# An addition over 90 columns in front of every gather of a graph layer's main loop

### What is the reference?

```python
h = jnp.maximum(_layernorm(x), 0.0)                       # 12500 x 64
edge_in = jnp.concatenate([h[src], h[dst], dist], axis=1)  # 212500 x 129
e = silu(edge_in @ eW1 + eb1)                              # 212500 x 128
e = silu(e @ eW2 + eb2)
agg = segment_sum(e, src, num_segments=12500)
node_in = jnp.concatenate([h, agg], axis=1)
out = x + silu(node_in @ nW1 + nb1) @ nW2 + nb2
```

### What was edited?

A new tile `tick` of 128 x 90 fp32 values is made. In the main loop GpSimd runs, before each gather, an addition of 90 columns of the constant `iof` to itself, written to `tick`. The first addition of a group follows the two waits of the group, in the place of a semaphore increment that did no arithmetic. Each addition waits for the addition before it, by the semaphore `gt` that the additions count up. Nothing reads `tick`.

```diff
+        tick = sb("tick", [P, 90], fp32)
...
                     if u == 0:
                         ge(e, s["z1"], g - 3)
                         e.wait_ge(s_rec[k], i * 16 + 16)
-                        e.sem_inc(s["gt"], 1)
+                    ge(e, s["gt"], i * 16 + (4 * k + u))
+                    e.tensor_tensor(tick[:, :], iof[:, 0:90], iof[:, 0:90], ALU.add).then_inc(s["gt"], 1)
                     e.indirect_dma_start(G[k * U + u], None, q_d,
                                          bass.IndirectOffsetOnAxis(ap=RB[k][:, u, 1:2], axis=0))\
                      .then_inc(s_g[k * U + u], 16)
```

### What does the profiler show before the change?

One profiled execution on the slowest core, in us unless ns is written; L12 is line 12 of the kernel. 1 busy time (PEld: TensorE's weight loads), 2 busy tenths in 40 slices (PEclk: granted clock), 3 DMA queues, 4 the chain that ended last, 5 costly groups with the idle time before them and its releaser, 6 DMA issues.

```text
span 3742.4 us, 87300 instructions
## 1 busy us (share of the span) xinstructions
PE 3084.7 (82%) x24183; PEld 2571.4 (69%) x24184; DVE 2358.1 (63%) x7760; ACT 1867.0 (50%) x4061; POOL 2701.5 (72%) x2778
## 2 busy tenths in 40 slices
PE   5688888888896888888888888888888888887679
PEld 4377767666775777777777777777777777776654
DVE  8787777777774566666666666666666665655441
ACT  0376776776775444444444444444444444444321
POOL 0188888888888777777777777777777777776530
PEclk9787887988886999999999999999999999999889
DMA  2000000000000222222222222222222222225992
GB/s 79 3 15 22 17 15 22 17 15 22 17 12 15 55 54 54 54 54 53 54 54 54 54 53 54 54 53 54 54 54 54 54 54 53 54 53 49 38 77 54
DMA packets 379597, 161.57 MB, mean 43 GB/s; under 512 B 324822, under 2 KB 347670, under 8 KB 379478
## 3 DMA queue, kind: packets, MB, share of 16 engines
q0 software_dynamic: 75008, 126.93, 17.3%
q1 hardware_dynamic: 304310, 32.32, 7.0%
q10 hardware_dynamic: 160, 0.85, 0.1%
HBM read 139.38 MB, written 20.53 MB: 43 GB/s over the span
## 4 chain that ended last, share of the span: by engine, by line
PE 73%; issue 15%; DVE 8%; POOL 3%; SPq 1%; DMA 1%; DVEq 0%; ACT 0%; POOLq 0%
PE bk L886 13%; PE bk L905 13%; PE bk L896 11%; PE bk L884 8%; PE bk L815 8%; PE bk L874 5%; PE bk L894 3%; PE bk L801 2%; PE bk L803 2%; PE bk L802 2%; PE bk L847 1%; POOL rec_d L366 1%; DVE BIG L554 1%; DVE BIG L519 1%; DVE P L459 1%
## 5 line engine op out<-in xcount | busy, mean ns | idle before, releaser
L385 POOL DMA_INDIRECT GA<-q_d,RB x1876 | 1785.8, 952 | 628.6 <-issue 483.3
L693 DVE SCALAR_TENSOR_TENSOR GA<-c_bc,RB,GA 128x128 f32<-128x128 f32 x1876 | 607.2, 348 | 573.2 <-DMA GA<-q_d,RB 570.6
L884 PE MATMUL bk<-identf,GA 128*128 128x128 f32 x1876 | 538.9, 287 | 382.2 <-issue 378.2
L703 DVE TENSOR_TENSOR BIG<-bk,BIG 128x128 f32 x1876 | 546.0, 291 | 369.5 <-issue 176.7
L1061 ACT ACTIVATE ED<-bk,eb1c 128x512 f32<-128x512 f32 x469 | 322.3, 687 | 902.2 <-PE bk L886 900.0
L886 PE MATMUL bk<-OHS,P 128*128 128x128 bf16 x5628 | 746.8, 227 | 0.1
L886 PEld LDWEIGHTS bk<-OHS,P 128*128 x5628 | 541.4, 97 | 116.6 <-issue 0.2
L815 PEld LDWEIGHTS bk<-BIG 128*128 128x128 f32 x3328 | 518.8, 228 | 121.8 <-DVE BIG L554 60.1
L366 POOL DMA_INDIRECT rec_d<-BIG,GA x468 | 521.3, 1114 | 105.8 <-issue 81.3
L884 PEld LDWEIGHTS bk<-identf,GA 128*128 128x128 f32 x1876 | 266.8, 142 | 456.9 <-issue 456.5
L815 PE MATMUL bk<-BIG 128*128 128x72 f32 x3328 | 516.3, 308 | 55.4 <-DVE BIG L554 38.8
(11 more groups left out here) (182 smaller groups left out, 3059.8 us busy)
## 6 DMA issues: line engine op xcount, KB each, us to landing
GA<-q_d,RB POOLq DMA_INDIRECT x1876, 2.5
RB<-rec_d SPq DMA_DIRECT2D x469, 8.0 KB
rec_d<-BIG,GA POOLq DMA_INDIRECT x468
q_d<-QS SPq DMA_DIRECT2D x14, 448.0 KB, 3.3
rec_d<-ED SPq DMA_DIRECT2D x16, 236.0 KB, 10.4
hT_d<-HT SPq DMA_DIRECT2D x14, 224.0 KB, 2.7
P<-hT_d SPq DMA_DIRECT2D x8, 384.0 KB, 9.9
P<-in_x SPq DMA_DIRECT2D x8, 384.0 KB, 9.1
```

The costliest lines, as they stand in the source:

```text
L385: e.indirect_dma_start(G[k * U + u], None, q_d, bass.IndirectOffsetOnAxis(ap=RB[k][:, u, 1:2], axis=0))\
L693: ins = e.scalar_tensor_tensor(out=G[k * U + u], in0=c_bc[:, :], scalar=RB[k][:, u, 2:3].bitcast(fp32), in1=G[k * U + u], op0=ALU.mult, op ...
L703: e.tensor_tensor(AGG[:, ds(v, P)], banks[6 + k % 2][:, u * P:(u + 1) * P], AGG[:, ds(v, P)], ALU.add).then_inc(s["ad"], 1)
L884: e.matmul(z, G[k * U + u], identf[:, :], is_transpose=True, start=True, stop=False)
```

### How fast was the old version?

| | before |
|---|---|
| time, median of 3 runs | 3744.23 us (3741.31 to 3744.67) |
| time of the profiled execution | 3744.19 us |
| its span in the profile | 3742.4 us |
| POOL busy in the span | 2701.5 us (72%) |
| PE busy in the span | 3084.7 us (82%) |
| gathers (line 385) | 1876, mean 952 ns, 1785.8 us busy, 628.6 us idle just before them |
| TensorE's granted clock, 1500 to 3300 us | 1.00 of full speed |

### What did the forecast say?

GpSimd was taken to bound the main loop: 0.95 + 0.05 + 0.28 + 0.18 = 1.46 us a gather, less 1.257, times 1876 gives 380 us, cut to 320; 3744 + 320 = 4064, predicted 4065 us, range 3880 to 4300.

### Faster or slower?

The edit cost 11.1% of the run time.

| | before | after |
|---|---|---|
| time, median of 8 runs each | 3740.79 us | 4157.71 us |
| time of the profiled execution | 3744.19 us | 4152.93 us |
| its span in the profile | 3742.4 us | 4151.1 us |
| POOL busy in the span | 2701.5 us (72%) | 3384.7 us (82%) |
| PE busy in the span | 3084.7 us (82%) | 3209.1 us (77%) |

The kernel became slower: the ratio is 1.1114, 95% interval 1.1097 to 1.1131, which is 417 us. (The two profiled executions differ by 408.7 us: the first gather happened to start 9.8 us earlier in the second, at 1197.3 against 1207.1 us.)

A forecast was written before the change was run, and what follows sets the result against it.

The forecast's parts named there:

- GpSimd's pace: Main loop: GpSimd sets the pace, one gather each 1.257 us, 0.952 us work and 0.305 us gap.
- the gaps that change: Around each gather: the old 0.30 us gap goes, 0.05 us before the addition and 0.18 us after it come.
- the addition: GpSimd, before each gather: 90 columns estimated at 0.28 us, below 0.44 us in proportion to a 128-column comparison.
- Contention with VectorE: Main loop: contention between GpSimd and VectorE would add to the time; no size given.
- the rebate of 60 us: Main-loop gathers: transfers may get a little shorter behind arithmetic, so 320 us is taken of the 380 us sum.
- the way to the other side: Main-loop gathers lose 0.27 us, not 0.11, behind arithmetic: step 1.19 us, kernel near 3615 us; faster given 0.09.
- the number of gathers that pay: Main loop: the added time per step, 0.20 us, was multiplied by all 1876 gathers, giving 380 us.
- 0.8 us to spare in a group: TensorE, between second layer's last product and transposes of the next gathered rows: about 0.8 us of "issue" per group.
- The limit of 4.2 us a group: Main loop: GpSimd's gains count until a group of four gathers, 5.0 us, comes below TensorE's 4.2 us.

### Why was the prediction right?

The prediction was 4065 us, between 3880 and 4300, and the kernel took 4157.71 us against 3740.79 before: the direction and the range held, and the loss was 417 us where 320 had been forecast. Its sum was a gather of 0.95 us, a gap of 0.05, an addition of 0.28 and a gap of 0.18, less the old step from gather to gather of 1.257 us: 0.203 us for each of 1876 gathers, some 380 us, of which it took 60 off.

**The main cause.** GpSimd's work and its small constant gaps already filled the main loop without a remainder, and the additions lengthen its stream. The step from gather to gather grew from 1.257 to 1.495 us, and 0.238 us over the 1750 gathers that GpSimd paces are 417 us. With the same waits and counts but without the arithmetic the kernel took 3736.67 us against 3736.55 before; with one addition per group 3854.7 us; with additions of one column 3939.29 us; with 180 columns 4466.35 us. The steps were 1.257, 1.325, 1.373 and 1.675 us; the excess over 1.257 us, times 1750, is about 0, 119, 203 and 731 us, against measured losses of 0, 118, 203 and 730.

**Right: GpSimd's pace, and the gaps that change.** That the gap between two indirect transfers (0.30 us) is exchanged for two smaller ones was read from the stage before the loop, where arithmetic and transfers alternate. The two measured 0.16 + 0.02 us; the prediction had 0.18 + 0.05. That is 0.05 us a gather less than forecast.

**Too small: the addition.** The prediction put 0.28 us, a guess below a proportional 0.44 us from a comparison over 128 columns. It takes 0.347 us. This term was short by 0.067 us, some 117 us over 1750 gathers. The proportion is the wrong form: an addition of one column already takes 0.209 us, so a fixed part carries most of a short operation. The shortest additions, which are also the most common, took 0.20, 0.34 and 0.49 us for 1, 90 and 180 columns, which is 0.20 us and (0.49 - 0.20) / 179 = 1.6 ns for each further column. The Trainium skill, in the page GPSIMD Engine Reference, section "3.1 Elementwise — side-by-side cycle accounting", gives about 2.6 cycles an element for an addition of two tensors, which at that page's 1.2 GHz would be an estimate of 2.2 ns a column. This case's trace has 1.6 ns, so here the measured slope decides. Contention with VectorE, which the prediction expected on top, hardly lengthened the additions of 90 columns, whose mean is 0.347 us and shortest 0.34 (with 180 columns 0.530 and 0.49).

**Wrong: the rebate of 60 us.** The step that failed was "Transfers may get a little shorter behind arithmetic". It came from two scatters (indirect transfers that write) of the stage before, 1.05 us behind arithmetic and 1.16 behind a transfer. The gathers of the loop grew instead, from 0.952 to 0.970 us, and to 0.990 behind additions of one column. With it falls the way to the other side, by which gathers would become 0.27 us shorter and the kernel faster. That pair of scatters was not typical, and the trace of the kernel before shows it. An earlier pair (start and duration in us):

```profile
403.86 1.05 POOL L366 DMA_INDIRECT rec_d<-BIG,GA  x1 [0.17 <-issue]
405.21 0.96 POOL L366 DMA_INDIRECT rec_d<-BIG,GA  x1 [0.30 <-issue]
```

Over the whole stage 0.96 us is the most common duration of a scatter that follows a scatter at once (36 of 63), and 1.05 that of one that follows arithmetic at once (290 of 385): the opposite of the rebate.

**Wrong: the number of gathers that pay.** The sum multiplied by all 1876. The last ones do not pay: from the 1751st gather to the last it takes 209.6 us before and 208.8 us after, because a gather takes over 11 us from issue to landing there, in place of 2.5, with the DMA engines 0.9 busy, and GpSimd idles before the change. The additions fit into that idle time. At 0.238 us for each of the last 126 gathers this kept 30 us off the loss.

Together, over the 1750 gathers that pay: 355 us for the 0.203 us of the sum, 117 more for the addition, 35 more for a gather of 0.970 and not 0.95 us, 91 less for the smaller gaps. That is 416 us, against the 417 measured. Part of the closeness is luck: the rebate, the addition and the gather made the forecast 212 us too low, the gaps and the gathers of the tail (126 at 0.203 us) 117 too high.

**TensorE.** The prediction had it behind GpSimd with 0.8 us to spare in a group; over the stretch its idle time ahead of the transposes was 259.6 us in 358 groups, 0.73 us each. The change made a group 0.95 us longer. TensorE's idle time there rose to 1.36 us a group (409.1 us in 301), the rest went into slower products, and the granted clock of the stretch fell from 1.00 to 0.93: in one group eight products took 1.81 us at a clock of 0.55, in the next 1.03 at 1.00. This cost nothing, as the additions of 180 columns showed: the clock went down to 0.89, and GpSimd's idle time ahead of its additions stayed at 0.019 us.

**Open.** The shortest gathers took 0.94 us behind a gather and 0.96 behind an addition, in every kernel, so some 0.02 us come with the addition itself; why, no run shows. The rest of the growth with one column stands in gathers that ran beside VectorE's additions to gathered rows (0.998 us against 0.962 for the others, 1500 to 2400 us), which is no proof of the cause. The limit of 4.2 us a group that the prediction gave for TensorE was not reached, since no run shortened GpSimd's stream. That the tail's gathers are slow because padding records all point at the same row of `q_d` is argued from the code (unfilled records hold zeros), and wasn't tried.

### What carries over to other kernels?

First add up work and gaps of each engine over a stretch of the loop: an engine whose constant small gaps and work fill it without a remainder sets the pace, whatever its busy share says, and every instruction put into its stream costs its length, less what of a gap it displaces. Price a short operation by a fixed part and a slope, from rows of two sizes, not in proportion to its columns. Before a pair of rows becomes a term of the sum, see whether the other pairs of the stage say the same. And count only the iterations that this engine paces: look at the ends of a loop for stretches with another limit.

### What did the runs show of the hardware?

A semaphore wait and an increment between two gathers on GpSimd cost nothing that can be measured (3736.67 against 3736.55 us), and the gap in front of a gather stayed at 0.305 us.

GpSimd's additions slow VectorE's operations, though both are in different streams. VectorE's groups, 1500 to 3300 us, in the kernel before:

```profile
L693 DVE SCALAR_TENSOR_TENSOR GA<-c_bc,RB,GA 128x128 f32<-128x128 f32 x1432 | 461.6, 348 | 391.7 <-DMA GA<-q_d,RB 389.9
L703 DVE TENSOR_TENSOR BIG<-bk,BIG 128x128 f32 x1432 | 416.8, 291 | 280.7 <-issue 137.2 <-PE bk L905 2.3
L686 DVE TENSOR_SCALAR OHS<-iob,RB 128x128 bf16<-128x128 bf16 x1432 | 266.8, 260 | 33.7 <-issue 33.7
```

and in the kernel after:

```profile
L695 DVE SCALAR_TENSOR_TENSOR GA<-c_bc,RB,GA 128x128 f32<-128x128 f32 x1204 | 448.5, 391 | 502.5 <-DMA GA<-q_d,RB 501.2
L705 DVE TENSOR_TENSOR BIG<-bk,BIG 128x128 f32 x1205 | 350.8, 291 | 220.4 <-issue 101.6
L688 DVE TENSOR_SCALAR OHS<-iob,RB 128x128 bf16<-128x128 bf16 x1204 | 290.7, 362 | 28.3 <-issue 28.3
```

The bf16 comparison went from 260 to 362 ns and the operation with two tensors in SBUF from 348 to 391, while the one that reads PSUM (`bk`) stayed at 291. With the waits and counts alone they were 261, 349 and 292 ns, with additions of 180 columns 326, 456 and 292: the operation with two tensors in SBUF grows with the addition's length, the comparison does not do so evenly. The Trainium skill, page SBUF — State Buffer, section "SBUF: two separate sides", says that GpSimd and VectorE share one pair of ports, and that whichever comes first, an operation of GpSimd or one of VectorE with two SBUF inputs or in a two-port mode, holds it for the whole instruction. The trace agrees for the operation with two SBUF inputs, which grew, and for the one that reads PSUM, which did not; in which mode the comparison ran, no run here shows. It cost nothing here, because VectorE waits for the gathers (its idle time for them grew from 389.9 us in 1432 operations to 501.2 in 1204).
